# Q/K half copies split per block, and the transposes of the attention output moved to the start of each tile

### Which function is being tuned?

```python
x = x + attn(layernorm(x), Wq, Wk, Wv, gn_weight, gn_bias, Wout)
x = x + ffn(layernorm(x), gate_w, w_gate, w_up, w_down, sw_gate, sw_up, sw_down, shared_gate_w)

# attn: 16 heads of 64
scores = einsum('bhle,bhme->bhlm', Q, K) * Dm[None] / sqrt(64)    # Dm: gamma_h ** (l - m) for l >= m, else 0
out = einsum('bhlm,bhme->bhle', scores, V)
c = (c - mean) / sqrt(var + EPS)         # per head, over its 64 columns and all tokens
combined = (c * gn_weight + gn_bias) @ Wout

# ffn: 8 experts of 1408, 2 of them weighted per token, and a shared one
g = einsum('th,ehi->eti', x, w_gate); u = einsum('th,ehi->eti', x, w_up)
eo = einsum('eti,eih->eth', silu(g) * u, w_down)
out = einsum('te,eth->th', combine, eo) + sigmoid(x @ shared_gate_w.T) * so   # so: the shared expert
```

### What does the change do?

The one pair of copies per chunk becomes eight pairs of 512 columns, each waiting for the eviction of its own block of Q and of K, and for its own landing before the next pair is issued. `emit_combT_group`, which put one transpose group of the next tile behind each of experts 1 to 8, goes; every tile calls `emit_t512b` at its start, as the first tile did.

```diff
-            S("sld").n += 32
-
-            def qk2(s, qtgt=qkv_done_v, tgt=S("sld").n):
-                s.wait_ge(S("vcq").h, qtgt)
-                s.dma_start(out=qt2_sb[:, :], in_=qt_sb[HE:2 * HE, :]).then_inc(S("sld").h, 16)
-                ins = s.dma_start(out=kt2_sb[:, :], in_=kt_sb[HE:2 * HE, :])
-                ins.then_inc(S("sld").h, 16)
-                s.wait_ge(S("sld").h, tgt)
-            em("sync", qk2)
+            for et in range(8):
+                S("sld").n += 32
+
+                def qk2(s, et=et, qw=q_evac[et], kw=k_evac[et], tgt=S("sld").n):
+                    s.wait_ge(S(qw[0]).h, qw[1])
+                    s.wait_ge(S(kw[0]).h, kw[1])
+                    s.dma_start(out=qt2_sb[:, et * SC:(et + 1) * SC],
+                                in_=qt_sb[HE:2 * HE, et * SC:(et + 1) * SC]).then_inc(S("sld").h, 16)
+                    ins = s.dma_start(out=kt2_sb[:, et * SC:(et + 1) * SC],
+                                      in_=kt_sb[HE:2 * HE, et * SC:(et + 1) * SC])
+                    ins.then_inc(S("sld").h, 16)
+                    s.wait_ge(S("sld").h, tgt)
+                em("sync", qk2)
...
-            if t_i == 0:
-                emit_t512b(combt_sb, combT, s12[:, 0:8], s12[:, 8:16])
-                combT_done = S("vct").n
-                pet_tr_done = S("pet").n
-            else:
-                combT_done = pipe_state["combT_done"]
-                pet_tr_done = pipe_state["pet_tr_done"]
+            emit_t512b(combt_sb, combT, s12[:, 0:8], s12[:, 8:16])
+            combT_done = S("vct").n
+            pet_tr_done = S("pet").n
...
-                if t_i + 1 < NTILE and e >= 1:
-                    gdt = e - 1
-                    petn, vctn = emit_combT_group(gdt, combt_sb, combT,
-                                                  s12[:, 0:8], s12[:, 8:16],
-                                                  pipe_state["ldc_tgt"])
-                    if gdt == 7:
-                        pipe_state["combT_done"] = vctn
-                        pipe_state["pet_tr_done"] = petn
```

More of the change, by code:

```diff
@@ L395, in build_nc @@
                 evac_tgts.append(("vcq", S("vcq").n))
+                if kind == "q":
+                    q_evac[idx] = ("vcq", S("vcq").n)
+                elif kind == "k":
+                    k_evac[idx] = ("vcq", S("vcq").n)
                 em("vector", vqkv)
             qkv_done_v = S("vcq").n
-            S("sld").n += 32
-            def qk2(s, qtgt=qkv_done_v, tgt=S("sld").n):
-                s.wait_ge(S("vcq").h, qtgt)
-                s.dma_start(out=qt2_sb[:, :], in_=qt_sb[HE:2 * HE, :]).then_inc(S("sld").h, 16)
-                ins = s.dma_start(out=kt2_sb[:, :], in_=kt_sb[HE:2 * HE, :])
-                ins.then_inc(S("sld").h, 16)
-                s.wait_ge(S("sld").h, tgt)
-            em("sync", qk2)
+            for et in range(8):
[10 more added lines that the diff above has]
+                em("sync", qk2)
             qk2_done = S("sld").n
@@ L739, in build_nc @@
         next_piece = 3
[L741 to L766, removed]
         def emit_t512b(src_t, dst, scale_cols=None, shift_cols=None):
@@ L798, in build_nc @@
         wout_done_hist = {}
-        pipe_state = {}
         for t_i in range(NTILE):
@@ L845, in build_nc @@
                 em("sync", ldc)
-                pipe_state["ldc_tgt"] = S("sld").n
             vcw_tloc = []
```

### What did one profiled run look like?

The page is one execution under the profiler, slowest core; times in us unless marked ns, Lnnn a source line. Parts: engine busy times, 40 slices in busy tenths (PEclk is TensorE's granted clock), DMA queues, the critical chain, the costliest instruction groups (busy, mean ns, idle before and its releaser), DMA issues.

```text
span 5899.6 us, 65497 instructions; the slowest of 8 cores (5873.6 to 5899.6 us)
## 1 busy us (share of the span) xinstructions
PE 5002.2 (85%) x24644; PEld 2335.2 (40%) x24644; DVE 1434.5 (24%) x3601; ACT 1441.1 (24%) x3555; POOL 190.0 (3%) x333
## 2 busy tenths in 40 slices
PE   3555555489998999899989998999899989998999
PEld 1333333234443444344434443444344434443444
DVE  1455544421112111211121112111211121112111
ACT  1344444231213121312131213121312131213121
POOL 0000000000000000000000000000000000000000
PEclk9666666689999999999999999999899989999999
DMA  8777777624333434343434343434342434342433
GB/s 168 181 177 178 179 180 184 171 92 157 138 146 126 169 126 155 121 172 118 157 125 166 118 158 128 162 118 160 127 162 118 159 129 160 118 159 110 158 120 130
DMA packets 101251, 867.26 MB, mean 147 GB/s; under 512 B 9552, under 2 KB 9552, under 8 KB 65360
## 3 DMA queue, kind: packets, MB, share of 16 engines
q0 software_dynamic: 76048, 787.00, 40.1%
q1 hardware_dynamic: 24896, 76.09, 3.9%
HBM read 837.91 MB, written 103.02 MB: 159 GB/s over the span
## 4 chain that ended last, share of the span: by engine, by line
PE 73%; ACT 3%; DMA 2%; DVE 1%; issue 1%; ACTq 0%; DVEq 0%; SPq 0%; POOL 0%; POOLq 0%
PE psf L1058 24%; PE psf L1001 23%; PE psf L1005 23%; PE psf L864 2%; DMA wring<-wbf 1%; ACT silu_sb L1017 1%; ACT xln_bf L161 1%; DMA x_sb<-x 1%; ACT ucp_sb L1018 1%; DVE h_sb L1027 1%; PE psb L777 0%; DVE xln2T L791 0%; PE psb L751 0%; ACT L151 0%; ACT sqdump L135 0%
## 5 line engine op out<-in xcount | busy, mean ns | idle before, releaser
L1058 PE MATMUL psf<-wring,h_sb 128*128 128x512 bf16 x6336 | 1464.9, 395 | 152.8 <-DVE h_sb L1027 152.8
L1001 PE MATMUL psf<-xln2T,wring 128*128 128x512 bf16 x6336 | 1509.7, 381 | 1.7 <-DMA wring<-wbf 1.2
L1005 PE MATMUL psf<-xln2T,wring 128*128 128x512 bf16 x6336 | 1500.9, 380 | 0.0
L1017 ACT ACTIVATE silu_sb<-psf 128x512 bf16<-128x512 f32 x792 | 473.2, 598 | 3307.9 <-PE psf L1005 3307.8
L1058 PEld LDWEIGHTS psf<-wring,h_sb 128*128 128x128 bf16 x6336 | 635.8, 101 | 981.9 <-issue 300.8
L1027 DVE TENSOR_TENSOR h_sb<-silu_sb,ucp_sb 128x512 bf16<-128x512 bf16 x792 | 336.7, 425 | 2417.4 <-ACT ucp_sb L1018 2417.4
L1005 PEld LDWEIGHTS psf<-xln2T,wring 128*128 128x128 bf16 x6336 | 621.7, 98 | 752.6 <-issue 9.1
L1001 PEld LDWEIGHTS psf<-xln2T,wring 128*128 128x128 bf16 x6336 | 619.7, 98 | 744.8 <-issue 17.4
L1074 DVE SCALAR_TENSOR_TENSOR x_sb<-psf,c_sb,x_sb 128x512 f32<-128x512 f32 x576 | 432.4, 751 | 1120.4 <-PE psf L1058 1120.4
L1018 ACT CAST ucp_sb<-psf 128x512 bf16<-128x512 f32 x792 | 460.4, 581 | 0.0
L254 PE MATMUL psb<-eye_sb,xln_bf 128*128 128x128 bf16 x256 | 32.4, 302 | 320.1 <-ACT xln_bf L161 313.7
(11 more groups left out here) (102 smaller groups left out, 1873.8 us busy)
## 6 DMA issues: line engine op xcount, KB each, us to landing
wring<-wbf POOLq DMA_DIRECT2D x216, 2816.0 KB, 12.1
wbf<-stg POOLq DMA_DIRECT2D x36, 1408.0 KB, 5.6
x_sb<-x SPq DMA_DIRECT2D x64, 512.0 KB, 6.3
stg<-wg POOLq DMA_DIRECT2D x16, 1408.0 KB, 12.0
stg<-wu POOLq DMA_DIRECT2D x16, 1408.0 KB, 11.3
out<-x_sb SPq DMA_DIRECT2D x32, 512.0 KB, 14.6
wbf<-stg POOLq DMA_DIRECT2D x9, 1536.0 KB, 5.5
stg<-wd POOLq DMA_DIRECT2D x8, 1536.0 KB, 12.7
```

What stands on the lines that cost most here:

```text
L1001: t.matmul(gb, wring[:, wg0 + dt * IFF + it * C:wg0 + dt * IFF + (it + 1) * C], xln2T[:, dt * SC:(dt + 1) * SC], start=(dt == 0), stop=(dt ...
L1005: ins = t.matmul(ub, wring[:, wu0 + dt * IFF + it * C:wu0 + dt * IFF + (it + 1) * C], xln2T[:, dt * SC:(dt + 1) * SC], start=(dt == 0), st ...
L1017: sc.activation(silu_sb[:, (it % 2) * SC:(it % 2 + 1) * SC], gb, AF.Silu)
L1058: ins = t.matmul(db, h_sb[:, hb + it * SC + tloc * C:hb + it * SC + (tloc + 1) * C], wring[:, wd0 + it * D + dc * 512:wd0 + it * D + (dc + ...
```

### How long did it take before?

| | |
|---|---|
| time, median of 3 runs (lowest to highest) | 6407.15 us (5901.1 to 6702.66) |
| the profiled execution's own time | 5901.1 us |
| its span, slowest core (all cores) | 5899.6 us (5873.6 to 5899.6) |
| granted TensorE clock, mean of each core | 0.906 to 0.909 |
| TensorE matmul busy | 5002.2 us (85%) |
| VectorE, ScalarE, GpSimd busy | 1434.5 us, 1441.1 us, 190.0 us |
| HBM read, written | 837.91 MB, 103.02 MB |

### What did the forecast say?

GpSimd's weight conversion was taken to cap the attention phase's 40 us gain at 38 us. Before 5901.1 us, less 38 and less 8 for earlier loads, plus 10 in the expert phase: about 5865 us, range 5830 to 5908 us.

### Did it help?

The edit cost 1.6% of the run time.

| | before | after |
|---|---|---|
| time, lowest of the runs | 5899.48 us (13 runs) | 5999.44 us (11 runs) |
| time, median of the undisturbed runs (8 and 6) | 5908.0 us | 6005.9 us |
| ratio after to before, 95% interval | | 1.0164 (1.0151 to 1.0177) |
| profiled execution, its span | 5901.1 us, 5899.6 us | 6007.55 us, 6006.0 us |
| granted TensorE clock, mean of each core | 0.906 to 0.909 | 0.898 to 0.900 |

Some runs had the cores of a die at a lower granted clock than the others; such a run or die is left out of every ratio, median and difference here, and the rows of the run with the copies alone are from core 6, whose die was undisturbed.

The account below looks back on a forecast made before the run.

Parts of the forecast that it names:

- I reckon 4 us: Attention phase: each awaited pair of copies takes 4 us, leaving a wait of about 6 us and giving back 5 us a chunk.
- The other side that the prediction named: Strongest case for slower: a pair takes 5.5 us, each chunk loses 7 us, kernel about 5970 us; slower by over 2%: 0.04.
- The ceiling by the conversion: End of the attention phase: GpSimd's weight conversion, last issue 38.27 us before the end, limits the gain to at most 38 us.
- The head start of SyncE's loads: Start of the expert phase: if GpSimd ends last, SyncE's first loads precede the weight loads, saving 8 us of 38.92 us idle.
- The expert phase: 10 us predicted: Transposes gathered at each tile's start: 6.0 us in place of 4.6 us, a loss of 1.4 us in seven tiles, about 10 us.

### Why was the prediction wrong?

The prediction was 5865 us, 36 us faster; the kernel took 1.0164 of the time before (1.0151 to 1.0177), about 97 us more. The main cause of the slowdown is that each pair of copies (an eighth of the upper halves of Q and of K, which a chunk's attention needs) waits for the landing of the pair before it. In seven of eight chunks TensorE stood 20.7 to 23.8 us between the last v matmul and the attention, 158.8 us in all, where it had stood 91.5 us. With the copies cut and awaited in this way, and nothing else changed, the kernel took 5962.31 us against 5908.67. With the wait behind each pair then taken out, all but the last, TensorE didn't wait for the same 16 copies at all, and the kernel was at 0.9903 (0.9875 to 0.9932) of the time before. The second cause is in the expert phase: with the transposes of the attention output gathered at the start of each tile, and the copies as before, the kernel took 41.4 us more.

- **The step that failed: "I reckon 4 us" for a pair.** The prediction had worked out that a pair may take 3.2 us to be hidden, and it put its estimate near that, between 1.4 us by bytes and the 10.86 us that TensorE waited for the whole copy, with no row that said where between them. The time to hide the pairs was nearly as worked out, 25 us from the first issue to the end of v. A pair measured 5.0 to 6.4 us in the chunks beside the weight conversion (GpSimd's loads and stores of 1.4 MB), and some 2.7 us in the last chunk, after the conversion had ended. A copy of 64 KB, an eighth of the bytes, landed in 1.9 to 2.0 us at the median without the conversion, and in 3.3 (Q) and 5.4 us (K) with it, up to 8.2 us. A time in which 1 MB goes through under load says little of how long a small transfer takes to come back; a chain of eight pays that time eight times. The trace before had a nearer row: SyncE's 27 stores of 256 KB between 150 and 1000 us landed in 5.9 us at the median, and in 2.2 to 12.0 us. The other side that the prediction named, 5.5 us a pair and 5970 us, had the right mechanism, and the median of 6005.9 us lay above even that.
- The Trainium skill, page "DMA: Bandwidth & Descriptors", section "Anatomy of one DMA", has a fixed cost of about 2.0 us for a DMA issued by GpSimd, whatever its size. The last chunk's 1.9 to 2.0 us, of copies issued by SyncE, come out near it; the 3.3 and 5.4 us beside the conversion do not. The Trainium skill, the same page, section "Rules for kernel authors", says to issue early and to wait on the semaphore late; here issuing early and waiting at once lost 53.6 us, and issuing early with one late wait gained some 57 us.
- **The ceiling by the conversion.** GpSimd, which converts the weights through the whole attention phase, issued its last store 38.27 us before the phase ended, and the prediction took that for the most that could be gained. As a mechanism it was right, but the changed kernel never came near it: GpSimd had been done for 121.94 us when its attention phase ended. With the pairs not awaited it did set the end: TensorE was done at 1064.4 us and the phase ended at 1103.3, 45 us earlier than before. The 38 us were no fixed bound: with the small copies not awaited the last store itself was issued 19 us sooner, on the mean of the eight cores.
- **The head start of SyncE's loads**, that is, its first loads of the expert phase getting ahead of the weight loads, 8 us in the sum, was tied to GpSimd ending last, and in the changed kernel it didn't: TensorE idled 39.41 us for these loads, 38.92 before. Nor is it there where GpSimd did end last: with the pairs not awaited the first transposes came 37.5 us after SyncE's first issue (1103.31 to 1140.76), as before (37.3 us, 1148.33 to 1185.61). The phase went on for another 7.4 us after GpSimd's last issue, enough for a store to land (6.0 us at the median), and then both sets of loads started together.
- **The expert phase: 10 us predicted, 41.8 us in the profile**, and 41.4 us more with the transposes moved alone. Three terms were off. A transpose group between two experts was priced at its busy time of 0.39 us, but an expert with one most often takes 61.17 us and an expert without one 60.94 us, so a group cost 0.23 us, and moving the seven that stood between experts gave back 1.6 us a tile, not 2.7. The output projection was taken to be as long as before, without a reason; but behind the new stretch, in which TensorE was busy for 3.08 of 6.00 us, the granted clock fell from 1.00 to a mean of 0.89 over the projection of the second tile, with three microseconds at 0.50 (1.2 GHz in place of 2.4). The projection took 15.7 to 16.5 us a tile in place of 13.97, 15.7 us in all. With ten filler matmuls a tile put between the transposes the clock stayed at 1.00 and the projection at 13.97 us, and the kernel came to 1.0018 (1.0000 to 1.0035) of the time before. And the first expert of a tile, which the sum left out, takes 63.0 us on the mean in place of 62.0, some 7 us in eight tiles. Together: the stretch from the first transpose to the projection is 4.2 us longer in seven tiles, 29 us, less the 11 us given back, 15.7 us for the projection and 7 us for the first experts, 41 of the 41.8 us. TensorE also waited 4 us more for weights, mostly in later experts, so the sum closes to a few us only.

### What carries over to other kernels?

Cutting a transfer so that it can start earlier helps only if the pieces together land in the time that there is: issue each when its data is ready and wait once, for the last. Before a transfer is cut, look for a row in which a small one lands under the load of that stage, and multiply by the number of links if each is awaited. A bound read from another engine's end, as the 38 us here, holds only as long as the change leaves that engine's pace alone. Work that fits between dense matmuls cost TensorE less than its busy time here; gathered into a block that another engine paces, it cost the length of the block and a slower clock behind it.

### What did the runs show of the hardware?

- A 64 KB copy within SBUF, issued by SyncE, landed in 1.9 to 2.0 us at the median with no other traffic of note, and in up to 8.2 us (K) beside the weight conversion, whose loads of 1408 KB took 11.7 us each; issuing the Q and the K copy took about 0.46 and 0.59 us.
- 16 such copies issued within 13 us, without a wait between them and beside the same conversion, were all hidden under 14 us of matmuls. The conversion was not slowed: its last store was issued at 1072.3 to 1095.9 us with them and at 1085.0 to 1116.2 us in the kernel before (eight cores each).
- The granted clock fell within the dense matmuls of the output projection, behind a stretch of transposes whose longest gap was 1.01 us and in which TensorE was busy for half of the time; the 64 matmuls that take 13.97 us at a clock of 1.00 took 15.66 us and more. With matmuls in the gaps it stayed at 1.00.
